# Text first: four state space rounds ahead of the image chain, and the text sums on TensorE

### What does this kernel compute?

```python
# image tokens: three patch levels in Hilbert order, projected, interpolated to 256, then fused
t = x.reshape(...)[:, idx].reshape(B, h*h//16, 16*p*p*3) @ W.T + b      # p = 1, 2, 4
img = concat([interp_linear(level, 256) for level in levels]) @ Wf.T + bf
# text tokens
e = word_table[ids] + npi_table[n] + posi_table[p] + modalities_table[m] + seg_table[s]
e += time2vec(age) + time2vec(delays)      # sin(tau*w + b), the last element without the sine
txt = layer_norm(e) * gamma + beta
h = concat([img, txt], axis=1)             # 768 tokens for each b

# state space layer on layernorm(h): the recurrence runs over b (2 steps);
# every token position has a state of its own
zxbcdt = x_t @ W_in
xBC = silu(xBC * w_last + conv_b); dt = softplus(dt + dt_bias); dA = exp(dt * A)
state = state * dA + (dt * x) * Bm
y = (state @ Cm + D * x) * silu(z)
h += rmsnorm(y) @ W_out
```

### Which lines change?

The order of the front is turned round. Text tiles are taken in pairs of the two b (`TEXT_ORDER`), and the rounds run text first (`ROUNDS`: tiles 2, 3, 4, 5, then the image tiles 0, 1). A text tile is now summed in PSUM by six products: the 0/1 matrix with the modality and segment rows, then the identity with the three gathered rows and with the two sine blocks. The norm of the text is done in two halves, each right behind its tiles. The steps of the image chain stand between the first four rounds, on VectorE and on TensorE; the image tiles are normed, turned and projected to step sizes after round 3, and rounds 4 and 5 follow. The small square roots on GpSimd stand between the gathers. The clearing of `sorted_x` waits for half of the text rows; the down weights of the experts are loaded once the pixels are read, and the up weights still after the image rows.

```diff
+TEXT_ORDER = (0, 4, 1, 5, 2, 6, 3, 7)
+ROUNDS = (2, 3, 4, 5, 0, 1)
...
 @block.sync
+            sp.wait_ge(h_txt, 4)
             sp.dma_start(sorted_x.rearrange("(n p) d -> p n d", p=P),
...
+            sp.wait_ge(pix_ok, 1)
+            for e in [E0] + list(range(E0)):          # dnw loads
...
             sp.wait_ge(h_img, 4)
             for e in [E0] + list(range(E0)):          # upw0, upw1 loads
...
 @block.gpsimd
-            for j in range(NTT):
+            for q, j in enumerate(TEXT_ORDER):
                 for k in range(3):
                     g.indirect_dma_start(out=emb[:, j, k * D:(k + 1) * D], ...)
+                if q == 6:
+                    text_root(0)
             for c in range(2 * GP):
                 g.indirect_dma_start(out=pix[...], ...)
+                if c == 2:
+                    inverse_root(0, 0)
+                if c == 11:
+                    text_root(1)
+                if c == 17:
+                    inverse_root(0, 1)
...
 @block.vector
-                link(v.tensor_tensor(x, emb[:, j, 0:D], emb[:, j, D:2 * D], ALU.add))
-                link(v.tensor_tensor(x, x, emb[:, j, 2 * D:3 * D], ALU.add))
-                link(v.tensor_tensor(x, x, ps[:, j // 2, (j % 2) * D:(j % 2 + 1) * D], ALU.add))
-                ...                                   # and four more additions a tile
+            text_args(0); text_args(1); mod_seg(); text_args(2); patch_order()
+            hot_step(0); hot_step(1); text_args(3); text_row_stats(0); text_row_stats(1)
+            hot_step(2); hot_step(3); text_args(4); text_row_stats(2); text_row_stats(3)
+            text_variance(0)
+            hot_step(4); hot_step(5); text_args(5); text_rows(0)
+            hot_step(6); hot_step(7); text_args(6); normalise(0, 0); text_args(7)
+            hot_step(8); hot_step(9)
+            for q in range(4, NTT):
+                text_row_stats(q)
+            text_variance(1); fold_weights(); patch_rows(); text_rows(1); normalise(0, 1)
+            dt_first(0); patch_bias(); dt_second(0); coarse_levels(); dt_third(0)
+            mix(0); mix(1); add_mixed(0); pixel_rows(); mix(2); pixels_turned()
+            add_mixed(1); fine_level(); image_rows(); mix(3); add_mixed(2); variance(1, 0)
+            normalise(0, 2); dt_first(1); add_mixed(3); dt_second(1); dt_third(1)
+            mix(4); normalise(1, 0); mix(5); add_mixed(4); variance(1, 1); add_mixed(5)
...
 @block.tensor
+            def text(q):
+                j = TEXT_ORDER[q]
+                o = ps[:, q // 2, (q % 2) * D:(q % 2 + 1) * D]
+                mm(o, ms1h[:, j * P:(j + 1) * P], mstab, start=True, stop=False)
+                pe.wait_ge(rows_in[j], 48)
+                for k in range(3):
+                    mm(o, ident[:], emb[:, j, k * D:(k + 1) * D], start=False, stop=False)
+                pe.wait_ge(sin_out, q + 1)
+                mm(o, ident[:], sin_buf[:, q % 4, 0], start=False, stop=False)
+                mm(o, ident[:], sin_buf[:, q % 4, 1], start=False, stop=True).then_inc(txt_ps, 1)
...
+            text(0); text(1); patches(0); patches(1); text(2); text(3); patches(2); patches(3)
+            text(4); patches(4); patches(5); text(5); patches(6); patches(7); text(6)
+            part_turned(0, 0); text(7); patches(8); patches(9); coarse_patches()
+            part_turned(0, 1); step_sizes(0); coarse_levels()
+            ...                                       # project(0, 0..3), project(1, 0..2)
+            mixed_turned(0); project(1, 3); mixed_out(0)
+            ...                                       # project(2, 0..2)
+            mixed_turned(1); project(2, 3); mixed_out(1); pixels_turned()
+            ...                                       # project(3, 0..2)
+            mixed_turned(2); project(3, 3); fine_level(); mixed_out(2); image()
+            pe.wait_ge(h_img, 4)
+            mixed_turned(3); mixed_out(3); part_turned(0, 2); step_sizes(1)
+            ...                                       # project(4, 0..3), project(5, 0..2)
+            mixed_turned(4); project(5, 3); mixed_out(4); mixed_turned(5); mixed_out(5)
```

More of the change, by code:

```diff
@@ L568, in _ @@
                 ).then_inc(pix_in, 16)
[L569 to L578, removed]
+                if c == 2:
[4 more added lines that the diff above has]
+                    inverse_root(0, 1)
+            mixed_root(0)
+            mixed_root(1)
+            inverse_root(0, 2)
+            mixed_root(2)
+            inverse_root(1, 0)
+            mixed_root(3)
+            mixed_root(4)
+            inverse_root(1, 1)
+            mixed_root(5)
+            for k in range(1, 4):
                 for n in range(NC):
-                    if (k, n) not in ((1, 0), (2, 0)):
+                    if (k, n) not in ((1, 0), (1, 1), (2, 0)):
                         inverse_root(k, n)
@@ new lines, in patch_rows, with patch_bias @@
+            def patch_rows():
+                dve.wait_ge(t12, 1)
+                v.tensor_copy(t1T.rearrange("p (a b) -> p a b", b=CH), ps[0:64, 4:6, :]).then_inc(t12_sb, 1)
+                v.tensor_copy(t2T, ps[:, 6, 0:N2]).then_inc(t12_sb, 1)
+            def patch_bias():
+                dve.wait_ge(y12, 1)
+                for b in range(B):
+                    v.tensor_tensor(y1[:, b], ps[0:V1, 4 + b, 0:EMB], b1b, ALU.add)
+                    last = v.tensor_tensor(y2[:, b], ps[0:V2, 6 + b, 0:EMB], b2b, ALU.add)
+                last.then_inc(y12_sb, 1)
@@ new lines, in coarse_levels, with pixel_rows @@
+            def coarse_levels():
+                dve.wait_ge(yT_ps, 1)
+                v.tensor_copy(yT[:, 1], ps[0:64, 5, :])
+                v.tensor_copy(yT[:, 2], ps[0:64, 6, :]).then_inc(yT_sb, 1)
+            def pixel_rows():
+                dve.wait_ge(pix_in, 16 * 2 * GP)
+                for b in range(B):
+                    for tt in range(TI):
+                        last = v.tensor_copy(pixb[:, b, tt].rearrange("p (j c) -> p j c", c=3),
+                                             pix[:, tt].rearrange("p (j b c) -> p b j c", b=B, c=3)[:, b])
+                last.then_inc(pix_ok, 1)
@@ L750, in fold_weights, with text_args @@
                 last.then_inc(w_ssm, 1)
-            dve.wait_ge(ld_txt, 64)
-            for j in range(NTT):
+            def text_args(q):
+                j, sj = TEXT_ORDER[q], sin_buf[:, q % 4]
+                if q >= 1:
+                    dve.wait_ge(sin_arg, q)
                 for k in range(2):
@@ L785, in _ @@
[L785 to L801, removed]
@@ new lines, in text_variance, with text_rows @@
+            def text_variance(n):
+                w = slice(4 * n, 4 * n + 4)
+                v.tensor_scalar(evar[:, w], emv[:, w, 1], 1e-12, None, ALU.add).then_inc(emb_var, 1)
+            def text_rows(n):
+                dve.wait_ge(emb_rstd, n + 1)
+                for q in range(4 * n, 4 * n + 4):
+                    t = text_tile(TEXT_ORDER[q])
+                    last = v.scalar_tensor_tensor(out=h[:, t], in0=text_tile_ps(q), scalar=emv[:, q, 0:1], in1=gamma,
+                                                  op0=ALU.subtract, op1=ALU.mult)
+                link(last)
+                for q in range(4 * n, 4 * n + 4):
+                    t = text_tile(TEXT_ORDER[q])
+                    v.scalar_tensor_tensor(out=h[:, t], in0=h[:, t], scalar=erstd[:, q:q + 1], in1=beta,
+                                           op0=ALU.mult, op1=ALU.add).then_inc(h_txt, 1)
+                dve.wait_ge(h_txt, 4 * (n + 1))
+                part_stats(ln_tiles(0, n))
+                variance(0, n)
@@ L821, in text_stats, with part_stats @@
+            def part_stats(tiles):
                 for t in tiles:
@@ new lines, in variance, with normalise, image_rows @@
+            def variance(k, n):
+                v.tensor_scalar(part_of(vare[:], k, n), part_of(mv[:, :, 1], k, n), 1e-5, None, ALU.add).then_inc(ln_var, 1)
+            def normalise(k, n):
+                dve.wait_ge(ln_rstd, k * NC + n + 1)
+                for t in ln_tiles(k, n):
+                    v.tensor_scalar(xn[:, t], h[:, t], mv[:, t, 0:1], rstd[:, t:t + 1],
+                                    ALU.subtract, ALU.mult).then_inc(ln_x, 1)
+            def image_rows():
+                dve.wait_ge(img_ps, 4)
+                for c in range(4):
+                    v.tensor_tensor(h[:, (c // 2) * TB + c % 2], ps[:, 4 + c // 2, (c % 2) * D:(c % 2 + 1) * D], bfb,
+                                    ALU.add).then_inc(h_img, 1)
+                dve.wait_ge(h_img, 4)
+                part_stats(ln_tiles(0, 2))
+                variance(0, 2)
@@ L860, in mix, with dt_third @@
+            def dt_third(part):
+                lo, hi = (TI, TB) if part == 0 else (0, TI)
+                dve.wait_ge(dt_done, 3 * part + 3)
+                link(v.tensor_tensor(decay[:, lo:hi], decay[:, lo:hi], dtv[:, lo:hi], ALU.mult))
+            def mix(r):
+                i = ROUNDS[r]
+                xbc_i, yy_i = xbc[r % 2], yy[r % 2]
```

(258 more changed lines are left out.)

312 lines of the change are left out of this document (121 added, 191 removed).

### Where does the old version spend its time?

One profiled execution on the slowest core, in us unless ns is written; L12 is line 12 of the kernel. 1 busy time (PEld: TensorE's weight loads), 2 busy tenths in 40 slices (PEclk: granted clock), 3 DMA queues, 4 the chain that ended last, 5 costly groups with the idle time before them and its releaser, 6 DMA issues.

```text
span 1041.8 us, 14953 instructions
## 1 busy us (share of the span) xinstructions
PE 881.8 (85%) x5490; PEld 629.4 (60%) x5491; DVE 484.9 (47%) x1193; ACT 295.8 (28%) x679; POOL 239.6 (23%) x234
## 2 busy tenths in 40 slices
PE   2765798898699999996889999999889629999993
PEld 1153655756477777755535655554632529999993
DVE  6977357231111111155497777771359952222221
ACT  0000344210122222232305666666432002121210
POOL 7771001117000000054310001110212021444442
PEclk9865599589899999988878999999999859999997
DMA  8500860002111111031750321200161022666651
GB/s 191 170 3 1 240 170 0 1 8 76 39 34 34 33 35 34 27 86 42 132 142 2 47 48 22 28 2 2 35 215 50 0 76 82 210 198 203 204 159 14
DMA packets 67241, 80.68 MB, mean 77 GB/s; under 512 B 11743, under 2 KB 57493, under 8 KB 67180
## 3 DMA queue, kind: packets, MB, share of 16 engines
q1 hardware_dynamic: 57580, 67.16, 23.3%
q0 software_dynamic: 9600, 12.69, 5.2%
HBM read 62.61 MB, written 17.10 MB: 77 GB/s over the span
## 4 chain that ended last, share of the span: by engine, by line
PE 62%; DVE 14%; POOL 10%; issue 5%; ACT 3%; DMA 3%; SPq 1%; ACTq 0%; DVEq 0%; POOLq 0%
PE ps L1603 8%; PE ps L1778 6%; PE ps L1519 6%; PE ps L1795 6%; PE ps L1652 5%; PE ps L1500 4%; PE ps L1501 4%; PE ps L1785 3%; POOL arena L565 3%; POOL arena L559 2%; DVE tidx L1097 2%; DVE tval L1096 2%; POOL sorted_x L590 2%; DVE arena L1099 2%; PE ps L1510 2%
## 5 line engine op out<-in xcount | busy, mean ns | idle before, releaser
L1042 DVE TENSOR_REDUCE mxh<-ps 128x1 f32<-128x384 f32 x288 | 139.7, 549 | 37.0 <-PE ps L1603 22.0
L1603 PE MATMUL ps<-arena 99*128 99x384 bf16 (+1 forms) x576 | 141.2, 343 | 13.6 <-DMA arena<-split_rows 4.6
L1293 ACT ACTIVATE arena<-ps 128x384 f32<-128x384 f32 x288 | 119.7, 498 | 90.6 <-PE ps L1606 61.3
L974 DVE COPY arena<-ps 128x768 f32<-128x768 f32 x31 | 29.7, 958 | 160.5 <-PE ps L1510 160.5
L1603 PEld LDWEIGHTS ps<-arena 99*128 99x128 bf16 (+1 forms) x576 | 52.8, 100 | 79.0 <-DVE mxh L1042 20.7
L1778 PE MATMUL ps<-arena 128*128 128x192 f32 x384 | 67.7, 335 | 1.3 <-ACT arena L1318 1.3
L659 POOL DMA_INDIRECT out<-arena,slot_id x32 | 46.1, 1442 | 98.0 <-DVE arena L1134 90.5
L599 POOL DMA_INDIRECT arena<-sorted_y,slots x24 | 23.2, 966 | 196.6 <-DMA sorted_y<-arena 189.7
L1125 DVE TENSOR_TENSOR arena<-arena,ps 128x384 f32<-128x384 f32 x48 | 26.5, 555 | 87.8 <-ACT arena L1324 85.1
L1519 PE MATMUL ps<-arena 128*128 x372 | 65.7, 326 | 1.1 <-DVE arena L974 1.1
L1778 PEld LDWEIGHTS ps<-arena 128*128 128x128 f32 x384 | 65.2, 196 | 1.7 <-ACT arena L1318 1.7
(11 more groups left out here) (307 smaller groups left out, 1484.0 us busy)
## 6 DMA issues: line engine op xcount, KB each, us to landing
arena<-in_expert_head SPq DMA_DIRECT2D x16, 768.0 KB, 4.3
arena<-in_expert_down SPq DMA_DIRECT2D x16, 576.0 KB, 7.3
arena<-split_rows SPq DMA_DIRECT2D x72, 96.0 KB, 3.9
arena<-in_expert_tail SPq DMA_DIRECT2D x16, 384.0 KB, 5.0
arena<-in_down SPq DMA_DIRECT2D x9, 576.0 KB
arena<-in_up SPq DMA_DIRECT2D x9, 384.0 KB
split_rows<-arena SPq DMA_DIRECT2D x6, 576.0 KB, 5.7
sorted_x<-zero SPq DMA_DIRECT2D x1, 2976.0 KB, 16.2
```

The costliest lines, as they stand in the source:

```text
L1042: v.tensor_reduce(mxh[:, r % 24, half:half + 1], ps[:, 5 + k % 3, 0:HALF], AX.X, ALU.max).then_inc(row_free[k % 3], 1)
L1293: sc_.activation(pbuf[:, u % NPB, half * HALF:(half + 1) * HALF], ps[:, 2 + (2 * u + half) % 3, 0:HALF], ACT.Exp).then_inc(p_sb, 1)
L1603: last = mm(o, x[0:rows, G % 3, s, i * P:(i + 1) * P], y[0:rows, G % 3, s, half * HALF:(half + 1) * HALF], start=True, stop=not diag)
```

### What were the times without the change?

| | before |
|---|---|
| time, median of 3 runs | 1040.35 us |
| profiled execution: its time | 1043.57 us |
| profiled execution: span | 1041.8 us |
| busy: TensorE / VectorE / ScalarE / GpSimd | 881.8 / 484.9 / 295.8 / 239.6 us |
| mean granted TensorE clock | 0.895 of full speed |

### What did the forecast say?

One chain of text gathers, pixel gathers, image chain, norm and step sizes was taken to bound the front; 43 us less 19 leaves about 24 us, so 1016 us, 8 times in 10 between 1006 and 1027 us.

### Did it help?

The kernel now needs 0.94% less time.

The changed kernel takes 1031.25 us, the median of five runs (1028.14 to 1033.96 us), against 1040.42 us before: a ratio of 0.9906 with a 95% interval of 0.9878 to 0.9935. So it is 9.2 us faster, where 24 us were forecast. The profiled execution after is the slowest of the five, 1033.96 us with a span of 1032.2 us.

What follows compares the result with a forecast made beforehand.

Steps and rivals of the forecast that it cites:

- the first mix 43 us earlier: End of the front: the first mix was to end at about 97 us instead of 139.9, 43 us earlier.
- 19 us given back in the rounds: Rounds: about 6 us image products, 2 to 3 us waiting before round 3 is finished, about 10 us for restarting the pipeline.
- second start: After round 3 the pipeline empties; norm, turning, step sizes and projection of image tiles cost about 10 us over a running round.
- first start: Before the first mix: second half of the text rows at about 67 us, end of the first mix at about 97 us.
- what leaves the path: Way to the first round: 44 us of pixel gathers and most of the image chain were to be taken off it.
- the text sums: TensorE ahead of the first round: six products a text tile, about 16 us for eight tiles, or 31 at half clock.
- Most of the image chain: Front: together with the 44 us of pixel gathers, most of the image chain was to leave the way to the first round.
- the rounds with the image chain: Rounds TensorE already fills: image products add about 6 us, with 2 to 3 us of waiting before round 3 is finished.

### Why was the prediction wrong?

**The outcome and its main cause.** The forecast was 1016 us: the first mix 43 us earlier, less 19 us given back in the rounds. The kernel takes 1031.25 us instead of 1040.42. In the profiled runs the first mix ends 34.3 us earlier, 27.5 us of that are given back before the last mix, and the span is 9.6 us shorter. The main cause is a second start of the pipeline behind round 3, the last of the four text rounds: 27.5 us pass there between two mixes, 18.9 more than the 8.6 of a running round, where 10 more were forecast. With rounds 4 and 5 run on without a second start (they repeat the projection of text tiles, and the turning and step sizes of the image tiles are left out), that gap fell to 8.87 us and the kernel took 1017.63 us. The other place is a mix that stands behind a wait in VectorE's queue, where 18.6 us pass; with the mix of round 3 moved one line up, ahead of the image rows, that gap fell to 10.3 us and the kernel took 1024.37 us. Against the forecast, 8.7 us are missing at the first start and 8.9 us at the second; some 3 us came back behind the last mix.

**Right: what leaves the path.** It was said that the pixel gathers leave the way to the first round. They do: the first projection starts at 92 us, while gathers are still being issued. It was also said that the text sums come onto TensorE as a cost, six products a tile; what they save on VectorE had no price in the forecast. With the sums put back on VectorE in the new order, the first mix ended at 118.4 us and the kernel took 1045.45 us, more than before the change. So the new order alone is worth nothing here; order and sums pay together.

**Mis-sized: the first start.** The prediction put the text rows at 67 us and the end of the first mix at 97 us, 30 us behind them. In the profiled run they are at 70.9 and 105.7 us; in three other kernels with the same code up to there the rows are done at 67.3 to 68.3 us and the first mix ends at 102.9 to 105.3 us. So the text rows were about right, and differ by some us from run to run; the step that failed is the one behind them, 34.6 to 37.3 us where 30 were forecast. "Most of the image chain" was taken to leave the way, but the coarse levels, 4.2 us at half clock behind a wait of 1.3 us, stayed in TensorE's queue ahead of the first projections. With them moved behind, the first mix ended 31.9 us after the text rows, 3 to 5 us sooner. What is left is not explained; TensorE's clock, at half from 70 to 94 us after the change, is an open candidate.

**Mis-sized: the second start.** This step failed by the most. The prediction let the pipeline empty after round 3 and start again with norm, turning, step sizes and projection of the image tiles. That is what happens, but it was priced at 10 us more than a running round; it costs 18.9 us (27.5 less 8.6). The row to price it by stood in the trace before: there, from the first turning of the normed tiles to the end of the first mix (139.92 us), 31.6 us pass for 12 tiles (chain of waits: start us, us, what):

```profile
108.35 0.45 PE ps L1382
```

After the change four tiles take 20.8 us (146.8 to 167.7 us), because turning, copies, step sizes, projections and SiLU still follow one another. A part of it is the clock. TensorE stood idle from 132.9 to 140.3 us and the granted clock fell to half; the output product of round 3 then took 4.2 us instead of 1.95. With products whose result nobody reads put into that wait, the clock stayed full until the step sizes were done, and the gap between the mixes was 23.0 instead of 27.5 us; the time of that kernel, 1027.24 us, can't be told from the change's. So 4.5 us of the excess are shown, in one trace, to be the clock; that the half clock of the projections, from 151.5 to 160.5 us, costs some us more is read from the trace alone, and no run tested it.

**Right in size, wrong in cause: the rounds with the image chain.** It was said that 6 us of image products fall into rounds that TensorE fills, and that 2 to 3 us of waiting come on top. The excess over running rounds is 8.6 us from the first to the fourth mix (34.5 less three times 8.64). The image products do take 5.6 us there (0.4, 1.0 and 4.2). But TensorE is not full: it idles 7.4 us ahead of round 3's turning, not 2 to 3, because VectorE waits 5.4 us for the image products with a mix behind that wait which has its inputs. That the sum still came out is luck: the three projections of a next round (4.7 us), which a running round holds, are missing there. With that mix moved one line up, the idle time ahead of the turning was 1.2 us; 3.5 us of idle time then stood ahead of round 3's output product, which waited for an addition behind the image rows. The Trainium skill, "TensorE: Matmul & The Clock Gate", part 1, in the section on the array's architectural detail, says that VectorE's queue is strictly first in, first out; the 5.4 us of wait in front of a ready mix agree.

**Not told apart.** Without the second start the gap is 18.6 us smaller and the profiled span 16.6 us, but the ratios differ by 12 us only. Two things blur it. The profiled run after the change is 2.7 us above the median of its five. And the stretch from the first row written for the experts to the end of the span, whose work no experiment changed, took 809.7 us after the change, 813.0 us without the second start, and 807.4 to 813.0 us over the seven traces of kernels with the new order; why it varies isn't shown. So a few us gained in the front need not show in one kernel's time. And the first start was not seen at full clock: useless products put there to keep TensorE busy didn't hold it.

### What carries over to other kernels?

Whoever splits a pipeline so that one half starts early pays for a second start: price it by the first start's own rows, from the first turning to the first result, and not by a running round. In an in-order queue a step that waits belongs behind the ready work; look for the idle time before a group and ask what stands behind it. And when a bound is taken off the path, list what is left in each queue ahead of the first result, small products too.

### What did the runs show of the hardware?

TensorE's granted clock went to half, 1.2 of 2.4 GHz, and stayed there with the engine busy all the time. In the run with useless products among the small patch products ahead of the first round, PE was busy 2.00 of 2.00 us from 72 to 74 and from 80 to 82 us, while the PEclk column read 0.50; before the fall it had alternated small patch products (12 rows by 64 columns) with the added ones, without a gap since 68.0 us, behind a wait of 0.76 us. After the change the clock also fell at about 150.5 us, when TensorE had waited 1.21 us and then worked at products of six columns for 1.3 us. The Trainium skill, "TensorE: Matmul & The Clock Gate", section "Part 1: The HAM clock gate (the "warmup" mystery)", says that half rate is the default and activity releases it, by how busy the engine has been; the two levels agree with the rows here, and a busy column in the profile was not enough to hold the upper one.

The runs spread more with the new order: 1028.1 to 1034.0 us after the change and 1021.2 to 1032.5 us with the mix moved up, against 1040.2 to 1042.0 us before (1037.7 to 1041.7 us in the widest set of the kernel before); without the second start it was 1015.6 to 1018.1 us. Stretches with the same code vary from trace to trace: in four kernels the first mix ends at 102.9, 104.6, 105.3 and 105.7 us. What sets this is not shown.
